# Softmax maxima of an attention kernel: turned by VectorE and moved by DMA instead of turned by TensorE, with index scatters gathered at a round's end

### Which function is being tuned?

```python
def _L0_attn_ref(x, W_Q, W_K, W_V, W_o):      # x: 8 x 512 x 256, 16 heads of 16
    Q, K, V = (heads(W_Q), heads(W_K), heads(W_V))
    scores = jnp.einsum('bhqd,bhkd->bhqk', Q, K) / D_HEAD ** 0.5
    causal = jnp.triu(jnp.full((S, S), -jnp.inf, dtype=scores.dtype), k=1)
    scores = scores + causal
    probs = jax.nn.softmax(scores, axis=-1)
    out = jnp.einsum('bhqk,bhkd->bhqd', probs, V)
    out = out.transpose(0, 2, 1, 3).reshape(B, S, D_MODEL)
    return out @ W_o
...
    x = x + _L0_attn_ref(_L0_cond_ref(x, itok_B_0_7, L0_cond_weight, L0_cond_bias), L0_attn_W_Q, L0_attn_W_K, L0_attn_W_V, L0_attn_W_o)
    x = x + _L0_ffn_ref(_L0_cond2_ref(x, itok_B_0_7, ...), L0_ffn_w1, ..., L0_ffn_gate_b)
    return x
```

### Which lines change?

- VectorE writes the high and low part of a pair's maxima into a tile of 128 x 32 and turns it with one `transpose` (blocks of 32 x 32). SyncE then issues four DMA transfers that bring the turned rows to partitions 24, 56, 88 and 120 of `q_sb` (a high and a low row for each of the two heads); each transfer brings 32 of every 128 queries for all four rows, in 64 runs of 128 bytes. The four TensorE products, their bank, and ScalarE's two copies for each pair are gone.
- The products by keys wait for the transfers. They stand 4 steps behind the scores, not 5, and the products by values, the normalisation and its scaling one step earlier as well. The last fillers move up by one step, and a round has one step less.
- The eight scatters of a round are issued together after its last pair, ahead of the last four weight pieces, one round earlier than before, instead of two by two after every second pair.
- In the last steps the two normalisation turns take banks 4 and 5.

```diff
@@ -73,9 +73,9 @@
 PT_AT = {0: 0, 3: S, 1: S + P, 2: 2 * S}
 PT_COLS = 2 * S + 2 * P
-M_ROW = 32
-MM_COLS = P + 2 * TB
-M_LAG, ST_LAG, PV_LAG, NORM_LAG, SCALE_LAG = 4, 5, 12, 20, 21
+M_AT = 24
+M_COLS, M_TILE = 4 * TB, 32
+ST_LAG, PV_LAG, NORM_LAG, SCALE_LAG = 4, 11, 19, 20
 STEPS = NORM_LAG + 2 + 6 * (QUADS - 2)
 
...
@@ -92,7 +92,7 @@
 
 
-    return (chunk_at(step), chunk_at(step - ST_LAG), every(step - M_LAG, CHUNKS, PAIRS),
+    return (chunk_at(step), chunk_at(step - ST_LAG),
             every(step - PV_LAG, 2 * CHUNKS, QUADS), every(step - NORM_LAG, 4 * CHUNKS, KD),
             every(step - SCALE_LAG, 4 * CHUNKS, KD))
...
@@ -178,17 +178,15 @@
         take(name, "linear")
     for step in range(STEPS):
-        score, late, m, quad, norm, scale = work_at(step) if attends else (None,) * 6
+        score, late, quad, norm, scale = work_at(step) if attends else (None,) * 5
         for half in range(2) if score is not None else ():
             take(("s", *score, half), "score")
         for half in range(2) if late is not None else ():
             take(("st", *late, half), "st")
-        if m is not None:
-            take(("m", m), "score")
         if norm is not None:
-            take(("nn", norm), "score")
+            take(("nn", norm), "score" if step < TAIL_STEP else "end")
         if scale is not None:
-            take(("nr", scale), "score")
+            take(("nr", scale), "score" if step < TAIL_STEP else "end")
         for name, piece in fillers_at(step, attends, feeds, leads):
             if piece == 0 and name[0] not in ("bo", "gate", "softmax"):
...
@@ -273,8 +271,8 @@
 
         marks_sb = sb("marks_sb", [P, 3], F32, part_a)
-        mm_sb = sb("mm_sb", [P, MM_COLS], F32R, part_a)
-        id_r = sb("id_r", [P, P], F32R, part_a)
+        m_parts = sb("m_parts", [P, 2, M_TILE], F32R, part_a)
+        m_turned = sb("m_turned", [P, 2, M_TILE], F32, part_a)
         x1t = sb("x1t", [P, KD, S], F32, part_a)
         wc_sb = sb("wc_sb", [P, KD, D], F32, part_a)
...
@@ -537,10 +538,13 @@
         key_tiles_width = [sum(S - kb * P for kb in chunk) for chunk in KEY_CHUNKS]
 
-        def m_parts(part):
-
-            return (mm_sb[:, 0:P].rearrange("p (h c) -> p h c", h=2)[:, :, M_ROW:M_ROW + 2 * TB]
-                    .rearrange("p h (i s) -> p h i s", s=2)[:, :, :, part])
+        def m_part(g, part):
+
+            return m_parts[:, g % 2, 0:M_COLS].rearrange("p (h s i) -> p h s i", h=2, s=2)[:, :, part, :]
+
+        def rows_landed(eng, n):
+
+            eng.wait_ge(s_mrows[n % 2], 16 * TB * (n // 2 + 1))
 
         before_b = [Round.total(i) for i in range(8)]
...
@@ -606,6 +610,16 @@
                              wsplit[r:r + 1, :, :, :].rearrange("o p h n -> (o p) h n"),
                              max_dma_last_dim=4 * W_RUN).then_inc(s_w, 16)
+
+            def give_rows(rd, *pairs):
+
+                for g in pairs if rd.b is not None else ():
+                    n = rd.b * PAIRS + g
+                    sp.wait_ge(s_mturned, n + 1)
+                    for a in range(TB):
+                        sp.dma_start(q_sb[M_AT:P:M_TILE, g, :].bitcast(F32)
+                                     .rearrange("h (i a e) -> h i a e", a=TB, e=M_TILE)[:, :, a, :],
+                                     m_turned[a * M_TILE:a * M_TILE + M_COLS, n % 2, :]).then_inc(s_mrows[n % 2], 16)
 
             def turn(rd, last=False):
...
@@ -635,6 +649,7 @@
                             drained(sp, ("next", o), Round(rd.p))
                     load_in(b1_, e_next)
+                give_rows(rd, 0, 1)
                 if rd.p is not None:
                     wait_for(rd, free, x1s, v_x1)
...
@@ -647,15 +662,19 @@
                             sp.dma_start(wide[:, 0, :], bias[0:wide.shape[2]].partition_broadcast(P)).then_inc(s_bias, 16)
                     if rd.b is not None:
+                        give_rows(rd, 2)
                         filled(sp, ("hid", KF - 1), rd)
                         sp.wait_ge(s_x1out, 16 * (rd.p + 1) + 1)
                         load_lora_first(e)
+                        give_rows(rd, *range(3, PAIRS))
                         wait_for(rd, full, hs, v_h)
                         load_lora_last(e)
                     sp.wait_ge(s_hdone, v_hdone)
                     sp.sem_inc(s_tick, 1)
                     sp.dma_start(hrows[bass.ds(p * S, S), :].rearrange("(t p) d -> p t d", p=P),
                                  h_sb[:, :, :]).then_inc(s_hout, 16)
+                else:
+                    give_rows(rd, *range(2, PAIRS))
 
             e0 = expert_of(0)
...
@@ -901,7 +920,7 @@
                         g, u = late
                         if u == 0:
-                            drained(pe, ("m", g), rd)
+                            rows_landed(pe, b * PAIRS + g)
                         for half in range(2):
                             vacant(pe, ("st", g, u, half), rd)
...
@@ -911,14 +930,6 @@
                                 if c == len(KEY_CHUNKS[u]) - 1:
                                     done(ins, n, rd)
-                    if m is not None:
-                        n = ("m", m)
-                        vacant(pe, n, rd)
-                        pe.wait_ge(s_msplit, b * PAIRS + m + 1)
-                        for i in range(TB):
-                            ins = mm(at(n, rd)[:, i * P:(i + 1) * P], mm_sb[:, 2 * i:2 * i + P], id_r[:, :],
-                                     start=True, stop=True)
-                        done(ins, n, rd)
                     if norm is not None:
                         n = ("nn", norm)
...
@@ -1165,7 +1173,7 @@
                             take(rd, n_fill, piece)
                         continue
-                    _, late, m, quad, _, _ = work_at(step)
+                    _, late, quad, _, _ = work_at(step)
                     if late is not None:
                         g, u = late
...
@@ -1176,13 +1184,6 @@
                             taken(nc.scalar.activation(probs_t[:, (2 * g + half) % PT_SLOTS, S * u:S * u + width],
                                                        at(n, rd)[:, 0:width], ACT.Exp), n, rd)
-                    if m is not None:
-                        n = ("m", m)
-                        filled(act, n, rd)
-                        for half in range(2):
-                            rows = slice(STRIP * half + M_ROW, STRIP * half + M_ROW + 2)
-                            ins = nc.scalar.copy(q_sb[rows, m, :], at(n, rd)[rows, :])
-                        taken(ins, n, rd)
                     for n_fill, piece in rd.fillers(step):
                         take(rd, n_fill, piece)
...
@@ -1414,8 +1416,8 @@
                             give_slots(rd, 0)
                         continue
-                    score, _, m, _, norm, scale = work_at(step)
-                    quad = work_at(step - 1)[3]
+                    score, _, _, norm, scale = work_at(step)
+                    quad = work_at(step - 1)[2]
                     if quad is not None and quad % 2 == 1:
                         n = ("pv", quad)
...
@@ -1435,12 +1437,17 @@
                         if u == CHUNKS - 1:
                             drained(dve, ("s", g, u, 1), rd)
-                            if g > 0:
-                                filled(dve, ("m", g - 1), rd)
-                            V.tensor_copy(m_parts(0), nmax[:, g % 2, :, :]).then_inc(s_mhigh, 1)
-                            dve.wait_ge(s_mhigh, b * PAIRS + g + 1)
-                            V.tensor_tensor(m_parts(1), nmax[:, g % 2, :, :], m_parts(0).bitcast(F32), ALU.subtract
+                            n = b * PAIRS + g
+                            V.tensor_copy(m_part(g, 0), nmax[:, g % 2, :, :]).then_inc(s_mhigh, 1)
+                            dve.wait_ge(s_mhigh, n + 1)
+                            V.tensor_tensor(m_part(g, 1), nmax[:, g % 2, :, :], m_part(g, 0).bitcast(F32), ALU.subtract
                                             ).then_inc(s_msplit, 1)
+                            dve.wait_ge(s_msplit, n + 1)
+                            if n == 0:
+                                dve.wait_ge(s_mzero, 1)
+                            if n > 1:
+                                rows_landed(dve, n - 2)
+                            V.transpose(m_turned[:, g % 2, :], m_parts[:, g % 2, :].bitcast(F32)).then_inc(s_mturned, 1)
                     if norm is not None:
                         n = ("nn", norm)
...
@@ -1631,15 +1638,14 @@
                                    ).then_inc(s_wsplit, 16)
 
-            def put(q, first, last):
+            def put(q):
 
                 if q < 0:
                     return
-                if first == 0:
-                    pool.wait_ge(s_put, q + 1)
-                    if q == 0:
-                        pool.wait_ge(s_pads, 16)
-                for i in range(first, last):
+                pool.wait_ge(s_put, q + 1)
+                if q == 0:
+                    pool.wait_ge(s_pads, 16)
```

(32 more changed lines are left out.)

### What did one profiled run look like?

The page is one execution under the profiler, slowest core; times in us unless marked ns, Lnnn a source line. Parts: engine busy times, 40 slices in busy tenths (PEclk is TensorE's granted clock), DMA queues, the critical chain, the costliest instruction groups (busy, mean ns, idle before and its releaser), DMA issues.

```text
span 1380.9 us, 26539 instructions
## 1 busy us (share of the span) xinstructions
PE 1267.6 (92%) x8129; PEld 943.5 (68%) x8130; DVE 796.8 (58%) x1845; ACT 641.9 (46%) x1230; POOL 610.1 (44%) x929
## 2 busy tenths in 40 slices
PE   5888999999999999899999878199999999999997
PEld 3545666666656656566666557188888888888886
DVE  3564765666657656567666644255555555555553
ACT  4364564564654645554655632033433333334332
POOL 2333443443463563553544562334445444544442
PEclk9568999999999999999999989599999999999999
DMA  7112313313334434333333459286552225352221
GB/s 282 62 46 77 127 55 123 117 50 132 103 64 114 105 85 93 111 65 114 115 73 108 78 80 132 44 300 202 162 175 44 42 38 174 55 163 35 42 26 11
DMA packets 64973, 138.78 MB, mean 101 GB/s; under 512 B 13283, under 2 KB 35302, under 8 KB 64626
## 3 DMA queue, kind: packets, MB, share of 16 engines
q0 software_dynamic: 31072, 67.47, 20.5%
q1 hardware_dynamic: 33826, 70.32, 17.8%
HBM read 88.20 MB, written 51.54 MB: 101 GB/s over the span
## 4 chain that ended last, share of the span: by engine, by line
PE 62%; DMA 17%; POOL 8%; ACT 5%; issue 4%; DVE 4%; POOLq 0%; SPq 0%; DVEq 0%; ACTq 0%
PE bank L717 56%; DMA w_rest<-in_w_all 11%; DMA wsplit<-w_rest 6%; PE bank L1001 4%; POOL w_rest L1627 3%; ACT probs_t L1177 2%; DVE nmax L1433 2%; POOL id_table L1644 1%; ACT q_sb L1184 1%; POOL w_high L1625 1%; POOL wsplit L1631 1%; PE bank L993 1%; POOL probs_t L1608 1%; DMA id_table<-route_sb,slot_id 1%; ACT ot_sb L1193 0%
## 5 line engine op out<-in xcount | busy, mean ns | idle before, releaser
L1433 DVE TENSOR_REDUCE nmax<-bank 128x1 f32<-128x512 f32 (+3 forms) x512 | 221.0, 483 | 121.1 <-PE bank L717 119.6
L1177 ACT ACTIVATE probs_t<-bank 128x512 f32<-128x512 f32 (+1 forms) x384 | 181.2, 525 | 116.0 <-PE bank L717 115.7
L1215 ACT ACTIVATE g<-z 128x512 f32<-128x512 f32 x142 | 89.8, 632 | 268.6 <-DVE z L1559 268.6
L717 PE MATMUL bank<-wst,g1t_high 128*128 x568 | 182.1, 402 | 0.9 <-DVE g1t_low L1544 0.9
L1697 POOL DMA_INDIRECT out<-y_sb,sid x71 | 114.3, 1610 | 144.1 <-DVE y_sb L1580 58.9
L1608 POOL TENSOR_SCALAR_AFFINE_SELECT probs_t<-probs_t 128x256 f32<-128x256 f32 x256 | 98.0, 411 | 151.5 <-ACT probs_t L1177 151.1
L1559 DVE TENSOR_TENSOR z<-bank,b_sb 128x512 f32<-128x512 f32 x142 | 98.1, 691 | 66.9 <-PE bank L717 56.3
L717 PE MATMUL bank<-q_sb,k_sb 64*128 64x512 f32 (+3 forms) x512 | 92.8, 397 | 24.6 <-ACT probs_t L1177 15.4
L717 PEld LDWEIGHTS bank<-wst,g1t_high 128*128 128x128 f32 x568 | 101.5, 188 | 19.2 <-issue 1.1
L717 PE MATMUL bank<-wst,g2t_high 128*128 x568 | 110.2, 292 | 1.5 <-DVE g2t_low L1544 1.5
L717 PE MATMUL bank<-wst,g1t_low 128*128 x284 | 111.1, 391 | 0.0
(11 more groups left out here) (209 smaller groups left out, 2875.2 us busy)
## 6 DMA issues: line engine op xcount, KB each, us to landing
wst<-wsplit SPq DMA_DIRECT2D x8, 4096.0 KB, 14.2
w_rest<-in_w_all POOLq DMA_DIRECT2D x64, 256.0 KB, 3.0
wsplit<-w_high POOLq DMA_DIRECT2D x64, 256.0 KB
wsplit<-w_rest POOLq DMA_DIRECT2D x64, 256.0 KB
hrows<-h_sb SPq DMA_DIRECT2D x8, 528.0 KB, 9.3
x_in<-in_xT SPq DMA_DIRECT2D x8, 512.0 KB, 5.1
wb_raw<-in_lora_wb SPq DMA_DIRECT2D x8, 512.0 KB, 3.7
x1t<-in_xT SPq DMA_DIRECT2D x8, 512.0 KB, 4.2
```

What stands on the lines that cost most here:

```text
L717: return nc.tensor.matmul(*a, **k)
L1177: taken(nc.scalar.activation(probs_t[:, (2 * g + half) % PT_SLOTS, S * u:S * u + width], at(n, rd)[:, 0:width], ACT.Exp), n, rd)
L1215: nc.scalar.activation(g[:, :], z[:, :], ACT.Gelu).then_inc(s_g, 1)
L1433: ins = V.tensor_reduce(nmax[:, g % 2, half, i:i + 1], at(n, rd)[:, cols], AX.X, ALU.max, negate=True)
```

### What were the times without the change?

| | before |
|---|---|
| time, median of 3 runs | 1380.23 us (1374.3 to 1380.92) |
| the profiled execution | 1383.24 us, span 1380.9 us |
| PE busy, whole span | 1267.6 us (92%) |
| DVE, ACT, POOL busy | 796.8 (58%), 641.9 (46%), 610.1 us (44%) |
| stretch 460 to 570 us (one round and a bit): PE, DVE, ACT, POOL busy | 100.91, 68.08, 60.06, 53.46 us of 110 |
| stretch 0 to 130 us (first round, no network to fill with) | 102.88, 62.05, 60.44, 44.28 us of 130 |
| products that turn the maxima (PE, x256) | 44.2 us busy |
| copies of the turned rows into `q_sb` (ACT, x128) | 74.0 us busy |
| row maxima (DVE, x512) | 221.0 us busy, 121.1 us idle before them |
| scatters into the lists (POOL, x64) | 65.6 us busy |

### What was predicted before the run?

The prediction took TensorE to bound the kernel in the rounds (100.91 of 110 us busy). Its terms, -40 for work removed, +50 for row waits and +12 for scatters, gave +22 us: 1402 us, range 1345 to 1438.

### Faster or slower?

The edit cost 6.9% of the run time.

The changed kernel took 1474.53 us, median of 4 runs (1463.28 to 1476.67), against 1378.74 us before on the same chip: ratio 1.0689 (95% interval 1.0644 to 1.0734), 95 us slower. The forecast was 1402 us. The experiments ran in two later sets, each with runs of the kernel before of its own (1369.17 and 1368.79 us), so they are compared by their ratios; where a ratio is turned into us without more, it is of these 1378.74.

What follows compares the result with a forecast made beforehand.

Steps and rivals of the forecast that it cites:

- the scatters together: GpSimd's six further scatters at a round's end delay the next masks, holding products by values in five rounds: say +12 us.
- the wait for the rows: At lag four TensorE waits 1.5 us for turned rows in 40 pairs: +60 us, some 10 absorbed by idle time.
- One step less in a round gives 5 us: One step less in each round, with ScalarE's copies not at the limit, gives perhaps -5 us in all.
- The products removed: Four turning products per pair leave TensorE's path, about 0.5 us net for each of 64 pairs: -35 us.

### Why the time is 95 us longer and not 22: the step taken away costs more than the rows' wait

The main cause of the measured outcome is that the products by keys, and with them everything behind, stand four steps behind the scores and not five. With the steps alone put back, the changed kernel took 1.0076 of the time before instead of 1.0689: 84 of the 95 us. With the scatters spread as before, the same step costs still more, 1.0848 against 0.9926, 127 us.

The 95 us can be followed edit by edit, beside the terms of the forecast:

| added in this order | forecast | measured |
|---|---|---|
| the scatters together, in the kernel before | +12 us | +59 (ratio 1.0425) |
| the turning moved to VectorE and DMA, at lag five | -35 | -48 (to 1.0076) |
| the step taken away, the rows not waited for | -5 | +28 (to 1.028) |
| the wait for the rows | +50 | +56 (to 1.0689) |
| sum | +22 | +95 |

In another order the parts are others: the turning at lag five with the scatters spread is -10 us, the step then +127, and the scatters put together in the end -22. In either order the step was priced too low, by 39 us (45 forecast with the wait for the rows, 84 measured) or by 82.

- **"One step less in a round gives 5 us": wrong, and the first step that failed.** Without any wait for rows, the step taken away already costs 28 us. The lag is not only a distance from maxima to products. The products by values moved with it and stand right after the scores, and the waits for ScalarE's exponentials grew from 11.8 to 20.5 us, those for VectorE's maxima from 5.0 to 15.4. The products of the next round's input moved to one step after that input is made: TensorE waits 2.8 us in each of six rounds for its low part. And the first products by keys came to a bank in which the last hidden product still stood, 2.2 us in each of six rounds. Together these four waits are 65.5 us, against 16.8 for the two that existed before. With fillers and banks moved so that the last two had more room, only 0.6% came back, inside the intervals of the two ratios; the rows' wait took over part of it. That the order of the products by values is what delays exponentials and maxima is read from the trace, and was not tried by itself; nor was any of the four distances put back alone.
- **What the step costs in one round.** In a round free of scatters, 98.0 us long before, the changed kernel needs 108.7 us and the same kernel at lag five 91.3. Of the 17.4 us between them, TensorE's waits for the turned rows are 3.6, other new waits 7.0 and longer busy time 6.9. Part of the last are ten products more that the stretch takes in. With the scatters spread, which do not yet run in this round, the number of products is the same as at lag five, and the round is 106.8 us: 11.4 more of waits and 4.1 more of busy time.
- **The wait for the rows: the mechanism right, the agreement in size partly luck.** The prediction had the chain of transpose, four issues and landing, 1.5 us of waiting in 40 pairs, and 50 us of it not absorbed. The trace shows 1.1 us in a typical pair, 27 waits of 34.0 us together in the rounds after the first, 32 of 37.6 with the first. With the transfers sent elsewhere and not waited for (and so the maxima left out of the exponentials) the kernel took 1.028 of before, so the wait costs 56 us. That this is near 50 comes from the clock, which the forecast left out: over six rounds idle time fell by 27.9 us and busy time by 31.0.
- **The clock: left out of the sum.** TensorE ran the six rounds from 167 to 840 us at a granted clock of 0.92, against 0.98 in the same rounds before and 0.97 without the rows' wait, and the last two of them at 0.89 and 0.88. After a wait of 2.19 us it ran at 0.50 through a stretch of 5.5 us. In the Trainium skill, "TensorE: Matmul & The Clock Gate", Part 1, the array's clock is halved by default and released by activity; the trace agrees, with 0.50 in that stretch after the wait.
- **The scatters together: 12 us forecast, 55 measured, and not where they were expected.** Alone, in the kernel before, they took it from 1369.17 to 1424.46 us (1.0425). The prediction counted the issues and took the delay of a weight piece behind scatters to vanish from the round. It moved instead: the piece behind eight scatters was ready 10.5 to 20.1 us after its issue, at the round's end, where the next masks wait for it, and TensorE waited up to 14.1 us, 41.1 in all, for the first masked exponentials of a round. In the changed kernel no such wait shows, since TensorE itself comes later. Spread out again, the scatters make the changed kernel slower, 1.0848, since row transfers issued among them let TensorE go on after up to 9.6 us and not 1.1. With transfers of rows in every pair, the scatters have a price wherever they stand: at lag five 1.0076 together and 0.9926 spread.
- **The products removed: right in kind, in size between 10 and 48 us.** The forecast was 35 us (64 pairs at its 0.5 us are 32). At lag five a round without scatters is 6.7 us shorter than before (98.0 to 91.3), PE busy time 94.09 to 87.29. With the scatters together the turning takes the kernel from 1.0425 to 1.0076, 48 us; with the scatters spread only 0.7% (0.9926) is left, 10 us, and 20.4 us go to rows whose landing was signalled late behind scatters.

So the direction was right, and one of its reasons, the wait for the rows, was foreseen. The size was missed by the other waits of the lost step, by the scatters and by the clock behind all of them.

### What carries over to other kernels?

A software pipeline's lag is not one distance: before a step is taken out of it, look at every consumer that moves with it, which bank it finds taken and which operand is only just made. Where TensorE had run at full clock, price many short waits at about twice their length, as here (27.9 us of idle time and 31.0 of busy time went together); fewer and longer ones cost less in proportion (35.0 us more of waits for masks, 55 us of time). A tiny transfer put where a matmul waits for it must be priced by what other transfers are unfinished at that moment, not by its size or its median landing. When several edits come together, test each alone as well: here one hid 55 us of another's cost.

### What did the runs show of the hardware?

- Four transfers of 2.0 KB, SBUF to SBUF, issued back to back take SyncE 2.2 us, and TensorE goes on 1.1 us after the last issue's end; among two scatters of 128 single words it was 9.6 us, while the DMA engines moved nothing in two stretches of 2.5 and 4.0 us of that time. A scatter itself is issued in 1.0 us and lands in 7.2 us (median before), in 8.2 with eight together in the changed kernel.
- In the Trainium skill, "DMA: Bandwidth & Descriptors", "Queues, rings and completion order", a transfer's semaphore increment lands only after every earlier write of the same engine, across its queues. That would make the signal of a row transfer wait for scatters that stand in another queue. The 9.6 us agree with it, and the idle DMA engines speak against mere crowding; no run changes the order by itself.
- After a wait of 2.19 us in the changed kernel, TensorE's granted clock was 0.50 from 492.0 to 497.5 us.
- VectorE's transpose of 128 x 32 f32 in 32 x 32 blocks takes 211 ns, in all 64 cases 211 to 214.
